# The last mixer's decayed sum: a scan on VectorE ahead of the output product, instead of a 128x128 decay matrix behind it

## The chip, the cores and the metric

The kernel runs on one core of one Trainium2 chip. The metric is the device time of one execution in microseconds (us), the lower the better. A measurement of this kernel can tell about 0.2% (7.4 us) from no change.

## What is computed

The program is a small language-model tower for 32 sequences of 128 tokens at width 256: a hashed token embedding, then four layers, each with a mixer ("attn") and a feed-forward part ("ffn"). The change lies in the mixer of the last layer alone:

```python
def _L3_attn_ref(x, in_proj_w, conv_w, conv_b, x_proj_w, dt_proj_w, dt_proj_b, A_log, D, out_proj_w):
    x_and_res = einsum('bsd,od->bso', x, in_proj_w)
    u, res = x_and_res[..., :512], x_and_res[..., 512:]
    u = causal_depthwise_conv(u, conv_w, taps=4) + conv_b
    delta = softplus(einsum('bsd,od->bso', u, dt_proj_w) + dt_proj_b)
    gated_u = u * sigmoid(delta)
    def step(state, u_t):                 # along the tokens of one sequence
        state = state * 0.9 + u_t * 0.1
        return (state, state)
    y = scan(step, 0, gated_u)
    return einsum('bsd,od->bso', y, out_proj_w) + res
```

The recurrence is linear, the same for every channel, and acts along tokens; the output product acts along channels. So the two can be done in either order, and the factor can stand anywhere.

## The kernel before

The program is written engine by engine, with no scheduler: each engine has its own list of instructions in the order of the code, and waits on semaphores. Between two parts of a layer, all engines meet (`end_stage`). The last mixer is stage 8. It works in 8 groups (`NG`) of 4 sequences, that is 512 tokens (`TOK`). Tokens lie along the partitions in the residual `H` and in `XN`; channels lie along the partitions, with 512 tokens in the free dimension, from `XT` on. All is fp32. Results of TensorE go to eight PSUM banks; a name such as `u0` or `w1` is one filling of one bank, `filled` waits for it, `stored` and `opened` wait until it has been read.

One group, TensorE (PE) first:

- PE transposes `XN` (fillings `xt0`, `xt1`, L265); ACT copies them to `XT` (L271).
- PE makes `u0` to `u3` (8 products of 512 columns with `WU3`). VectorE (DVE) copies each to `HT3` (L1575) and then does the convolution with 4 taps for each of the 4 channel tiles (L1581, 3 times L1584), every step waiting for the one before. The result is `UC`.
- PE does `outputs3` for the group before: `s` = `GU3` times `WO3` (16 products of 256 columns, tokens along the partitions), ACT copies `s` to `GS3` (L1029), then `w` = `XTR` times `WR3` (8 products, the `res` term) plus `DECAY` times `GS3` (4 products), accumulated in PSUM. `DECAY` is a 128x128 matrix with 0.05 times 0.9 to the power of the token distance.
- ACT copies `XT` to `XTR` (L1041) when `w1` is done.
- PE waits for `conv3_ready` and makes `d0` to `d3` (16 products of 512 columns with `WDT`). ACT takes the sigmoid (L1044), DVE gates (L1599) into `GU3`.
- DVE, between convolution and gating, adds `w` to the residual (L279) and normalises the next group (L233, L237, L239, POOL's L250, L244).

So `outputs3` of group g-1 stands on PE between `u` and `d` of group g. After the loop there is one more `outputs3` (stage `m3e`), for the last group, with nothing beside it. A product of fp32 numbers is two MATMUL records in the trace (so 16 products show as x32); a transpose is one. Lines L265, L271, L279 and L285 are helpers that other stages use too.

Of the kernel before, what the change touches and what calls it, by code (L numbers as in the profile page):

```python
# [16 lines left out]
P = 128  # L17
# [91 lines left out]
def fill_names(*parts):  # L109
    out = []  # L110
    for p in parts:
        if isinstance(p, tuple):
            out += [f"{p[0]}{i}" for i in range(p[1])]
        else:
            out += p if isinstance(p, list) else [p]
    return out


def build(nc, T, out, last_stage=99):
    ctx = ExitStack()  # L120
    with ctx:  # L121
# [8 lines left out]
        def signal(name, per):  # L130
            s = Signal(sem(name), per)
            signals.append(s)
            return s
# [18 lines left out]
        def cut(region, *shapes):  # L152

            at, views = 0, []
            for shape in shapes:
                n = int(np.prod(shape))
                v = region[:, at:at + n]
                if len(shape) == 2:
                    v = v.rearrange("p (a b) -> p a b", a=shape[0])
                elif len(shape) == 3:  # L160
                    v = v.rearrange("p (a b c) -> p a b c", a=shape[0], b=shape[1])
                views.append(v)
                at += n
            assert at <= region.shape[1], (at, region.shape)
            return views
# [29 lines left out]
        def filled(eng, st, name, g):  # L195

            b = st.bank(name)
            eng.wait_ge(bank_full[b], st.nth(name, g))
            return PS[:, b, :]
# [4 lines left out]
        def free(st, name):  # L204
            return bank_free[st.bank(name)]

        def read_by_pe(eng, st, name, g):

            eng.wait_ge(bank_full[st.bank(name)], st.nth(name, g))
# [19 lines left out]
        def ln_stats(v, group, n, mul=1.0, add=1e-5):  # L229
            v.wait_ge(xn_ready, n)  # L230
            v.wait_ge(rstd_ready, n)
            for j in range(GT):
                v.bn_stats(stats[:, j, :], H[:, group * GT + j, :]).then_inc(ln_chain, 1)  # L233
            v.wait_ge(ln_chain, n * 8 + 4)
            v.memset(small[:, 254:255], 0.0)
            for j in range(GT):
                v.bn_aggr(moments[:, j, :], stats[:, j, :]).then_inc(ln_chain, 1)  # L237
            v.wait_ge(ln_chain, n * 8 + 8)
            v.tensor_scalar(varb, moments[:, :, 1], mul, add, ALU.mult, ALU.add).then_inc(moments_ready, 1)  # L239
# [55 lines left out]
        def tokens(pe, st, prefix, g, X, W):  # L295

            for m in range(2):
                ps = opened(pe, st, f"{prefix}{m}", g)
                for j in range(2):
                    t = 2 * m + j  # L300
                    mm = matmuls(pe, ps[:, j * D:(j + 1) * D],
                                 [(X[:, k, t * P:(t + 1) * P], W[:, k, :]) for k in range(X.shape[1])])
                mm.then_inc(full(st, f"{prefix}{m}"), 1)
# [155 lines left out]
        silu_free = signal("silu_free", 4)  # L459


        m3 = fill.stage(fill_names(("xt", 2), ("u", 4), ("s", 2), ("w", 2), ("d", 4)), NG)
        m3e = fill.stage(fill_names(("s", 2), ("w", 2)), 1)
        WU3, WR3, WDT, WO3 = cut(regionB, (KD, INNER), (KD, D), (CI, INNER), (CI, D))
        HT3, UC, SG3, GU3, GS3, XTR = cut(rest, (CI, GT * PAD), (CI, TOK), (CI, TOK), (CI, TOK), (GT, D), (KD, TOK))
        xtr_ready, zeros3 = signal("xtr_ready", 1), sem("zeros3")
        HT3 = HT3.rearrange("p c (s t) -> p c s t", s=GT)
        V3 = stat1[:, 220:244]
# [1 line left out]
        pads3 = sem("pads3")  # L470
        sig3_ready, gated3 = signal("sig3_ready", CI), signal("gated3", CI)
        conv3_ready = signal("conv3_ready", CI)


        mr = fill.stage(fill_names(("xt", 2), "l"), NG)
# [175 lines left out]
        def _(pool):  # L651
# [99 lines left out]

            pool.memset(regionA[:, 0:2304], 0.0).then_inc(zeros_ready, 1)
            ln_rstd(pool, 54)
            pool.memset(GU3, 0.0).then_inc(zeros3, 1)
            pool.memset(XTR, 0.0).then_inc(zeros3, 1)
            with pool.Fori(0, NG) as g:
                ln_rstd(pool, g + 55)
# [42 lines left out]
        def _(act):  # L800
# [223 lines left out]
            end_stage(act, 7)  # L1024


            def store_s(st, g):
                for m in range(2):
                    act.activation(GS3[:, 2 * m:2 * m + 2, :],  # L1029
                                   filled(act, st, f"s{m}", g).rearrange("p (a b) -> p a b", a=2), ACT.Copy) \  # L1030
                       .then_inc(free(st, f"s{m}"), 1)

            with act.Fori(0, NG) as g:
                act.wait_ge(xtr_ready.sem, xtr_ready.at(g - 1, 1))
                store_xt(act, m3, g, "u3")
                read_by_pe(act, m3, "w1", g - 1)
                store_s(m3, g)
                read_by_pe(act, m3, "w1", g)
                stored(act, m3, "xt1", g)
                act.wait_ge(zeros3, 2)  # L1040
                act.activation(XTR, XT, ACT.Copy).then_inc(xtr_ready.sem, 1)  # L1041
                for m in range(CI):
                    act.wait_ge(gated3.sem, gated3.at(g - 1, m + 1))
                    act.activation(SG3[:, m, :], filled(act, m3, f"d{m}", g), ACT.Sigmoid, bias=DTB3[:, m:m + 1]) \  # L1044
                       .then_inc(free(m3, f"d{m}"), 1)
            store_s(m3e, 0)
            end_stage(act, 8)


# [30 lines left out]
        def _(v):  # L1080
# [224 lines left out]
            def step(ins):  # L1305
                ch.did(ins)
                ch.wait()
# [257 lines left out]
            v.wait_ge(w_loaded[7], 80)  # L1565
            v.memset(HT3[:, :, :, 0:TAPS - 1], 0.0).then_inc(pads3, 1)
            step(v.tensor_scalar(DTB3, V3[:, 4:8], -float(np.log(2.0)), None, ALU.add))
            ln_stats(v, 0, 54)
            ln_apply(v, 0, 54)
            v.wait_ge(pads3, 1)  # L1570
            with v.Fori(0, NG) as g:
                ch.loop(g, 12, NG)
                read_by_pe(v, m3, "d3", g - 1)
                for m in range(CI):
                    v.tensor_copy(HT3[:, m, :, TAPS - 1:PAD],  # L1575
                                  filled(v, m3, f"u{m}", g).rearrange("p (s t) -> p s t", s=GT)) \
                     .then_inc(free(m3, f"u{m}"), 1)
                for m in range(CI):
                    stored(v, m3, f"u{m}", g)
                    uc = UC[:, m, :].rearrange("p (s t) -> p s t", s=GT)  # L1580
                    step(v.tensor_scalar(uc, HT3[:, m, :, 0:P], V3[:, 8 + 4 * m:9 + 4 * m], V3[:, m:m + 1], ALU.mult,  # L1581
                                         ALU.add))
                    for t in range(1, TAPS):
                        ins = v.scalar_tensor_tensor(out=uc, in0=HT3[:, m, :, t:t + P],  # L1584
                                                     scalar=V3[:, 8 + 4 * m + t:9 + 4 * m + t], in1=uc, op0=ALU.mult,
                                                     op1=ALU.add)
                        if t < TAPS - 1:
                            step(ins)
                    ins.then_inc(conv3_ready.sem, 1)
                v.wait_ge(conv3_ready.sem, conv3_ready.at(g, CI))  # L1590
                residual(v, m3, g, "w", (g + (NG - 1)) % NG)
                nxt = (g + 1) % NG
                read_by_pe(v, m3, "xt1", g)
                ln_stats(v, nxt, g + 55)
                ln_apply(v, nxt, g + 55)
                read_by_pe(v, m3, "s1", g)
                for m in range(CI):
                    stored(v, m3, f"d{m}", g)
                    v.scalar_tensor_tensor(out=GU3[:, m, :], in0=SG3[:, m, :], scalar=1.0, in1=UC[:, m, :], op0=ALU.add,  # L1599
                                           op1=ALU.mult).then_inc(gated3.sem, 1)  # L1600
                ch.end()
            residual(v, m3e, 0, "w", NG - 1)
            end_stage(v, 8)
# [116 lines left out]
        def _(pe):  # L1720
# [350 lines left out]
            pe.wait_ge(w_loaded[7], 80)  # L2071
            def outputs3(st, g, group):

                pe.wait_ge(gated3.sem, gated3.at(group, CI))
                tokens(pe, st, "s", g, GU3, WO3)
                pe.wait_ge(xtr_ready.sem, xtr_ready.at(group, 1))
                for m in range(2):
                    stored(pe, st, f"s{m}", g)
                for m in range(2):
                    ps = opened(pe, st, f"w{m}", g)  # L2080
                    for j in range(2):
                        t = 2 * m + j
                        mm = matmuls(pe, ps[:, j * D:(j + 1) * D],
                                     [(XTR[:, k, t * P:(t + 1) * P], WR3[:, k, :]) for k in range(KD)] +
                                     [(DECAY, GS3[:, t, :])])
                    mm.then_inc(full(st, f"w{m}"), 1)

            pe.wait_ge(zeros3, 2)
            with pe.Fori(0, NG) as g:
                transpose_xn(pe, m3, g, g + 54)  # L2090
# [127 lines left out]
```

## Time and profile before

| | |
|---|---|
| median of 3 runs | 3722.81 us (3720.38 to 3724.45) |
| the profiled execution's own span | 4013.0 us |
| stage 8 in it | about 3175 to 3552 us |
| one group of stage 8 | 44.0 us (3343.33 to 3387.33 us) |
| PE busy over the span | 3182.1 us, 79% |
| VectorE busy | 2060.8 us, 51% |
| granted TensorE clock, mean | 0.780 |

The profile is one execution taken by the hardware profiler. A timeline row has the start in us from the span's start, the busy time in us, the engine, the line, the operation, what it writes and reads, and in brackets how long the engine had been idle and who ended that. The granted clock is a share of the full 2.4 GHz; 0.50 is the lower of the two levels, 1.2 GHz.

### The profile page before, as it was taken

What the parts mean: (1) busy time and instruction counts of PE and PEld (TensorE: products, weight loads), DVE (VectorE), ACT (ScalarE), POOL (GpSimd) and SP (SyncE); (2) the same over time, 40 slices, a digit from 0 to 9 for tenths busy, and PEclk for the clock granted to TensorE, in tenths of its full rate; (3) what the DMA queues carried; (4) which work ended last, traced back from release to release, by engine and by line L of the source; (5) the groups of instructions that cost most, each with busy time, mean ns of one, the idle gap of its engine ahead of it and who ended that gap; (6) DMA issues with size and microseconds to landing.
All of it is one profiled execution on the core that took longest, in us unless ns stands there. A gap on an engine that the chain in (4) does not pass through costs nothing. (4 is left out here: it accounts for less than half of the span.)

```text
span 4013.0 us, 39433 instructions
## 1 busy us (share of the span) xinstructions
PE 3182.1 (79%) x11754; PEld 1797.1 (45%) x11755; DVE 2060.8 (51%) x3868; ACT 892.8 (22%) x1670; POOL 458.4 (11%) x417
## 2 busy tenths in 40 slices
PE   1279999978999989997086888887888799971994
PEld 0145555554545444333063444444555444550562
DVE  1165665753333343466944557566878644543112
ACT  0133333401000010134661312311111122120221
POOL 7710010110000000000002211210000000003003
PEclk9578888878888888888577778877777788865786
DMA  2100000010000000000000000000000300021113
GB/s 45 43 1 0 0 0 0 0 56 15 0 0 0 0 11 0 0 0 0 0 0 22 0 0 0 0 0 24 0 0 0 132 0 0 0 75 41 49 55 103
DMA packets 67668, 67.46 MB, mean 17 GB/s; under 512 B 26352, under 2 KB 57482, under 8 KB 66996
## 3 DMA queue, kind: packets, MB, share of 16 engines
q1 hardware_dynamic: 53988, 45.43, 3.7%
q0 software_dynamic: 7168, 15.74, 1.5%
q10 hardware_dynamic: 6480, 5.90, 0.4%
q8 instruction: 15, 0.25, 0.0%
q14 instruction: 17, 0.14, 0.0%
HBM read 46.86 MB, written 20.19 MB: 17 GB/s over the span
## 5 line engine op out<-in xcount | busy, mean ns | idle before, releaser
L285 PE MATMUL ps<-work,weights_b 128*128 128x512 f32 x1552 | 817.2, 693 | 37.8 <-ACT work L271 24.3
L285 PEld LDWEIGHTS ps<-work,weights_b 128*128 128x128 f32 x1552 | 316.3, 206 | 501.5 <-issue 481.4
L285 PE MATMUL ps<-weights_b,work 128*128 128x256 f32 x1792 | 492.2, 440 | 43.3 <-issue 13.0
L285 PEld LDWEIGHTS ps<-weights_b,work 128*128 128x128 f32 x1792 | 371.9, 210 | 162.9 <-issue 57.8
L285 PE MATMUL ps<-work,weights_a 128*128 128x512 f32 x768 | 390.6, 677 | 17.4 <-ACT work L271 17.4
L285 PE MATMUL ps<-work 128*128 128x352 f32 (+1 forms) x968 | 332.4, 505 | 17.9 <-DMA weights_a<-l_fbias 10.2
L250 POOL TENSOR_TENSOR small<-small 128x4 f32<-128x4 f32 x72 | 72.6, 1008 | 2080.5 <-DVE small L239 2072.1
L285 PEld LDWEIGHTS ps<-work,weights_a 128*128 128x128 f32 x768 | 151.8, 199 | 245.2 <-issue 245.2
L285 PEld LDWEIGHTS ps<-work 128*128 128x128 f32 x968 | 200.7, 216 | 132.6 <-issue 79.6
L285 PE MATMUL ps<-weights_a,work 128*128 128x256 f32 (+1 forms) x448 | 114.1, 416 | 151.0 <-ACT work L945 131.6
L271 ACT ACTIVATE work<-ps 128x512 f32<-128x512 f32 x144 | 80.6, 596 | 627.0 <-PE ps L265 626.8
L265 PE MATMUL ps<-consts,work 128*128 128x128 f32 x584 | 102.8, 334 | 113.9 <-DVE work L244 73.1
L1493 DVE TENSOR_TENSOR_SCAN work<-ps,work 128x512 f32<-128x512 f32 x128 | 152.2, 1209 | 50.7 <-PE ps L1952 50.7
L279 DVE TENSOR_TENSOR residual<-ps,residual 128x512 f32 (+1 forms) x86 | 58.7, 689 | 223.7 <-PE ps L285 221.6
L285 PEld LDWEIGHTS ps<-weights_a,work 128*128 128x128 f32 x448 | 92.6, 240 | 173.3 <-issue 157.3
L244 DVE TENSOR_SCALAR work<-residual,small 128x256 f32 (+1 forms) x288 | 127.2, 504 | 67.4 <-POOL small L250 67.4
L265 PEld LDWEIGHTS ps<-consts,work 128*128 128x128 f32 x584 | 85.3, 168 | 146.0 <-issue 128.8
L1764 PE MATMUL ps<-work 128*128 128x512 f32 x256 | 150.5, 673 | 0.0
L1943 PE MATMUL ps<-work 128*128 128x512 f32 x256 | 144.3, 717 | 0.0
L1728 PE MATMUL ps<-consts,work 128*112 128x128 f32 x32 | 8.8, 430 | 163.8 <-DVE work L1109 163.8
L1347 DVE TENSOR_REDUCE stat<-ps 128x512 f32 x96 | 66.3, 691 | 131.0 <-PE ps L285 131.0
L685 POOL DMA_INDIRECT work<-emb,work x128 | 121.4, 948 | 39.3 <-issue 38.3
(320 smaller groups left out, 4206.7 us busy)
## 6 DMA issues: line engine op xcount, KB each, us to landing
work<-w SPq DMA_DIRECT2D x28, 512.0 KB, 8.8
weights_b<-expert_rows SPq DMA_DIRECT2D x48, 128.0 KB, 2.1
expert_rows<-weights_a SPq DMA_DIRECT2D x5, 1152.0 KB, 17.2
expert_outputs<-weights_b ACTq DMA_DIRECT2D x45, 128.0 KB, 1.7
out<-residual SPq DMA_DIRECT2D x8, 512.0 KB, 3.2
work<-emb,work POOLq DMA_INDIRECT x128, 2.5
weights_b<-l_in SPq DMA_DIRECT2D x1, 1024.0 KB, 7.5
weights_b<-l_out SPq DMA_DIRECT2D x2, 512.0 KB, 6.6
```

The source lines that it names most:

```text
L244: ins = v.tensor_scalar(XN[:, j, :] if dst is None else dst[:, j, :], H[:, group * GT + j, :], moments[:, j, 0:1], rstd[:, j:j + 1], ALU.s ...
L250: pool.tensor_tensor(rstd, varb, minus_half, ALU.pow).then_inc(rstd_ready, 1)
L265: mm = pe.transpose(ps[:, j * P:(j + 1) * P], XN[:, j, k * P:(k + 1) * P], IDENT)
L271: act.activation(XT[:, k, :], filled(act, st, f"xt{k}", g), ACT.Copy) \
L279: v.tensor_tensor(h, ps.rearrange("p (a b) -> p a b", a=2), h, ALU.add) \
L285: mm = pe.matmul(out_ap, w, x, start=(i == 0), stop=(i == len(pairs) - 1))
L685: pool.indirect_dma_start(E4[:, s, 4 * j + h, :], None, T["emb"], bass.IndirectOffsetOnAxis(INDEX[:, s, h, j:j + 1], 0)).then_inc(rows_gat ...
L1347: v.tensor_reduce(MAX1[:, bass.ds(i * 48 + g * C1 + m, 1)], filled(v, f1a, f"{f}{m}", g), AX.X, ALU.max, apply_absolute_value=True).then_i ...
L1493: v.tensor_tensor_scan(DD[:, 4 * (b % 2) + i, :], filled(v, l2, f"x{b}_{i}", g), STARTS, 0.0, ALU.mult, ALU.add).then_inc(free(l2, f"x{b}_ ...
L1728: mm = pe.transpose(ps[0:HASH, j * P:(j + 1) * P], E1[:, j, :], IDENT)
L1764: pe.matmul(ps, QT[:, m, b * P:(b + 1) * P], KB[:, m, :, b * P:(b + 1) * P], start=False, stop=True).then_inc(full(a0, f"s{b}_{m}"), 1)
L1943: pe.matmul(ps.rearrange("p (r t) -> p r t", r=4), VT2[:, m, b * P:(b + 1) * P], QD[:, m, :, b * P:(b + 1) * P], start=True, stop=True) \
```

## The change

The scan replaces the matrix. DVE, after gating a group, runs four `tensor_tensor_scan` instructions (one for each channel tile, 128 partitions by 512 tokens): state = `KEEP` times state plus `GU3`, written to `YS3`. `KEEP` is 0.9 everywhere and 0 at the first token of each sequence, which resets the state. The factor 0.05 (0.1, and the halving that the gating already relied on) is multiplied into `WO3` once, ahead of the loop. PE's `outputs3` now accumulates `XTR` times `WR3` and `YS3` times `WO3` straight into `w`: 6 products for each token tile, where there were 4 for `s` and 3 for `w`. The fillings `s0`, `s1`, the buffer `GS3`, ACT's copies `store_s` and their waits are gone. With two names fewer, the fillings `w` and `d` move to other banks. Ahead of the loop VectorE has six new instructions (two memsets of `KEEP`, four scalings of `WO3`).

```diff
-        m3 = fill.stage(fill_names(("xt", 2), ("u", 4), ("s", 2), ("w", 2), ("d", 4)), NG)
-        m3e = fill.stage(fill_names(("s", 2), ("w", 2)), 1)
+        m3 = fill.stage(fill_names(("xt", 2), ("u", 4), ("w", 2), ("d", 4)), NG)
+        m3e = fill.stage(fill_names(("w", 2)), 1)
...
-            pool.memset(GU3, 0.0).then_inc(zeros3, 1)
+            pool.memset(YS3, 0.0).then_inc(zeros3, 1)
...
-            def store_s(st, g):
-                for m in range(2):
-                    act.activation(GS3[:, 2 * m:2 * m + 2, :],
-                                   filled(act, st, f"s{m}", g).rearrange("p (a b) -> p a b", a=2), ACT.Copy) \
-                       .then_inc(free(st, f"s{m}"), 1)
...
-                read_by_pe(act, m3, "w1", g - 1)
-                store_s(m3, g)
                 read_by_pe(act, m3, "w1", g)
...
+            v.memset(KEEP[:, :, 1:P], 0.9).then_inc(keep3, 1)
+            v.memset(KEEP[:, :, 0:1], 0.0).then_inc(keep3, 1)
+            for c in range(CI):
+                v.tensor_scalar(WO3[:, c, :], WO3[:, c, :], 0.05, None, ALU.mult).then_inc(keep3, 1)
             ln_stats(v, 0, 54)
             ln_apply(v, 0, 54)
             v.wait_ge(pads3, 1)
+            v.wait_ge(keep3, 2 + CI)
+            v.wait_ge(zeros3, 2)
...
-                read_by_pe(v, m3, "s1", g)
                 for m in range(CI):
                     stored(v, m3, f"d{m}", g)
                     v.scalar_tensor_tensor(out=GU3[:, m, :], in0=SG3[:, m, :], scalar=1.0, in1=UC[:, m, :], op0=ALU.add,
                                            op1=ALU.mult).then_inc(gated3.sem, 1)
+                read_by_pe(v, m3, "w1", g)
+                for m in range(CI):
+                    v.wait_ge(gated3.sem, gated3.at(g, m + 1))
+                    v.tensor_tensor_scan(YS3[:, m, :], KEEP.rearrange("p s t -> p (s t)"), GU3[:, m, :], 0.0, ALU.mult,
+                                         ALU.add).then_inc(scanned3.sem, 1)
...
-                pe.wait_ge(gated3.sem, gated3.at(group, CI))
-                tokens(pe, st, "s", g, GU3, WO3)
+                pe.wait_ge(scanned3.sem, scanned3.at(group, CI))
                 pe.wait_ge(xtr_ready.sem, xtr_ready.at(group, 1))
-                for m in range(2):
-                    stored(pe, st, f"s{m}", g)
                 for m in range(2):
                     ps = opened(pe, st, f"w{m}", g)
                     for j in range(2):
                         t = 2 * m + j
                         mm = matmuls(pe, ps[:, j * D:(j + 1) * D],
                                      [(XTR[:, k, t * P:(t + 1) * P], WR3[:, k, :]) for k in range(KD)] +
-                                     [(DECAY, GS3[:, t, :])])
+                                     [(YS3[:, c, t * P:(t + 1) * P], WO3[:, c, :]) for c in range(CI)])
```

PE in the loop of stage 8, from `outputs3` to the first products of `d`, before (L2074 is the wait for the gated group, `consts` is `DECAY`, L2095 the wait for the convolution):

```order
L2074 ISA
L192 REGISTER_ALU
L285 MATMUL ps<-weights_b,work 128x256 x16
L2076 REGISTER_ALU
L226 REGISTER_ALU
L285 MATMUL ps<-weights_b,work 128x256 x2
L285 MATMUL ps<-work,consts 128x256
...
L2095 ISA
L192 REGISTER_ALU
L285 MATMUL ps<-work,weights_b 128x512 x4
```

and with the change (L2078 is the wait for the scans, L2097 the one for the convolution):

```order
L2078 ISA
L2079 REGISTER_ALU
L192 REGISTER_ALU
L285 MATMUL ps<-weights_b,work 128x256 x24
L2097 ISA
L285 MATMUL ps<-work,weights_b 128x512 x8
```

The 16 products, the wait for ACT and the 12 products have become 24 products in one row, with no wait inside.

VectorE at the end of the loop's body, from the normalisation to the branch, before (L1599 is the gating):

```order
L244 TENSOR_SCALAR work<-residual,small 128x256 x4
L209 REGISTER_ALU
L226 REGISTER_ALU
L1599 SCALAR_TENSOR_TENSOR work<-work 128x512
L226 REGISTER_ALU
L1599 SCALAR_TENSOR_TENSOR work<-work 128x512
L226 REGISTER_ALU
L1599 SCALAR_TENSOR_TENSOR work<-work 128x512 x2
L1571 REGISTER_ALU
L1571 COMPARE_AND_BRANCH
```

and with the change (L1598 gates, L1603 is the scan, which this list names by the form of its instruction):

```order
L1598 SCALAR_TENSOR_TENSOR work<-work 128x512
L1602 REGISTER_ALU
L1603 SCALAR_TENSOR_TENSOR work<-work 128x512
L1602 REGISTER_ALU
L1603 SCALAR_TENSOR_TENSOR work<-work 128x512
L1602 REGISTER_ALU
L1603 SCALAR_TENSOR_TENSOR work<-work 128x512 x2
L1571 REGISTER_ALU
L1571 COMPARE_AND_BRANCH
```

The four scans stand between the last gating of a group and the first copy of `u0` of the next one.

VectorE ahead of the loop, with the change (before, L1561's counterpart is followed by BN_STATS at once):

```order
L1561 TENSOR_SCALAR stat<-stat 128x4
L1562 MEMSET work 128x4x127
L1563 MEMSET work 128x4
L1565 TENSOR_SCALAR weights_b<-weights_b 128x256 x4
L233 BN_STATS small<-residual 128x6 x4
```

The six new instructions stand ahead of the first group's statistics.

## Rows read from the trace of the kernel before

**Rows 1.** The page: span, busy time of the engines.

```profile
span 4013.0 us, 39433 instructions
PE 3182.1 (79%) x11754; PEld 1797.1 (45%) x11755; DVE 2060.8 (51%) x3868; ACT 892.8 (22%) x1670; POOL 458.4 (11%) x417
```

**Rows 2.** Timeline of PE over one group: u, s, w (first part), d, transposes, u.

```profile
3362.91 9.63 PE L285 MATMUL ps<-work,weights_b 128*128 128x512 f32 x16 [2.35 <-ACT work L271]
3372.35 8.19 PE L285 MATMUL ps<-weights_b,work 128*128 128x256 f32 x32
3381.28 1.22 PE L285 MATMUL ps<-weights_b,work 128*128 128x256 f32 x4 [0.73 <-issue]
...
3387.33 16.22 PE L285 MATMUL ps<-work,weights_b 128*128 128x512 f32 x32
3403.39 1.18 PE L265 MATMUL ps<-consts,work 128*128 128x128 f32 x8
```

**Rows 3.** Timeline of VectorE over the same group: gating, copies, convolution, residual.

```profile
3360.32 0.69 DVE L1599 SCALAR_TENSOR_TENSOR work<-work 128x512 f32<-128x512 f32 x1 [3.32 <-ACT work L1044]
3366.06 0.69 DVE L1575 COPY work<-ps 128x512 f32<-128x512 f32 x1 [5.05 <-PE ps L285]
...
3372.58 0.69 DVE L1575 COPY work<-ps 128x512 f32<-128x512 f32 x1 [1.33 <-PE ps L285]
3373.19 0.54 DVE L1581 TENSOR_SCALAR work<-work,stat 128x512 f32<-128x512 f32 x1
...
3382.23 2.33 DVE L1584 SCALAR_TENSOR_TENSOR work<-work,stat 128x512 f32<-128x512 f32 x3
3384.86 0.69 DVE L279 TENSOR_TENSOR residual<-ps,residual 128x512 f32 x1 [0.31 <-DVE work L1584]
3387.66 0.69 DVE L279 TENSOR_TENSOR residual<-ps,residual 128x512 f32 x1 [2.10 <-PE ps L285]
```

**Rows 4.** VectorE's scans of an earlier stage: their group, and two in a row.

```profile
L1493 DVE TENSOR_TENSOR_SCAN work<-ps,work 128x512 f32<-128x512 f32 x128 | 152.2, 1209 | 50.7 <-PE ps L1952 50.7
2175.08 2.34 DVE L1493 TENSOR_TENSOR_SCAN work<-ps,work 128x512 f32<-128x512 f32 x2 [6.31 <-PE ps L1952]
```

**Rows 5.** Weight loads between products of 512 columns, at the start and later.

```profile
3188.98 0.33 PEld L285 LDWEIGHTS ps<-work,weights_b 128*128 128x128 f32 x1 [0.52 <-issue]
3213.19 0.19 PEld L285 LDWEIGHTS ps<-work,weights_b 128*128 128x128 f32 x1 [0.30 <-issue]
```

**Rows 6.** Stretches of 2 us: stretch, length, busy PE, PEld, DVE, ACT, POOL, granted clock.

```profile
3363.00:3365.00 2.00, 2.00 (x4) 0.80 (x5) 0.00 (x0) 0.00 (x0) 0.00 (x0) 0.62 0.00 0
3365.00:3367.00 2.00, 2.00 (x4) 0.97 (x3) 0.69 (x1) 0.00 (x0) 0.00 (x0) 0.50 0.00 0
3367.00:3369.00 2.00, 2.00 (x5) 0.75 (x5) 0.43 (x1) 0.00 (x0) 0.00 (x0) 0.83 0.00 0
```

**Rows 7.** A shorter idle of PE in an earlier stage, and the clock behind it.

```profile
2850.88 1.29 PE L265 MATMUL ps<-consts,work 128*128 128x128 f32 x8 [1.76 <-DVE work L1541]
2851.00:2853.00 2.00, 1.17 (x8) 0.81 (x8) 1.85 (x5) 1.17 (x2) 0.00 (x0) 0.62 0.00 0
2853.00:2855.00 2.00, 1.96 (x4) 1.22 (x5) 1.90 (x4) 0.00 (x0) 0.00 (x0) 0.50 0.00 0
```

**Rows 8.** Ahead of the loop: VectorE's start; a scaling in place, a long memset, elsewhere.

```profile
3177.28 1.41 DVE L233 BATCH_NORM_STATS2 small<-residual 128x6 f32<-128x256 f32 x4
L1194 DVE TENSOR_SCALAR weights_b<-weights_b,small 128x256 f32<-128x256 f32 x4 | 1.1, 344 | 0.0
L1529 DVE MEMSET work<- 128x1408 f32 x1 | 1.2, 1232 | 6.1 <-PE ps L2014 6.1
```

**Rows 9.** Behind the loop: the last gating, s, w, the last residual.

```profile
3535.03 0.69 DVE L1599 SCALAR_TENSOR_TENSOR work<-work 128x512 f32<-128x512 f32 x1 [3.29 <-ACT work L1044]
3535.78 8.24 PE L285 MATMUL ps<-weights_b,work 128*128 128x256 f32 x32 [1.50 <-DVE work L1599]
3544.90 1.19 PE L285 MATMUL ps<-weights_b,work 128*128 128x256 f32 x4 [0.89 <-ACT work L1029]
3551.16 0.69 DVE L279 TENSOR_TENSOR residual<-ps,residual 128x512 f32<-128x512 f32 x1 [2.31 <-PE ps L285]
```

More of the change, by code:

```diff
@@ L459, in build @@
         silu_free = signal("silu_free", 4)
-        m3 = fill.stage(fill_names(("xt", 2), ("u", 4), ("s", 2), ("w", 2), ("d", 4)), NG)
-        m3e = fill.stage(fill_names(("s", 2), ("w", 2)), 1)
+        m3 = fill.stage(fill_names(("xt", 2), ("u", 4), ("w", 2), ("d", 4)), NG)
+        m3e = fill.stage(fill_names(("w", 2)), 1)
         WU3, WR3, WDT, WO3 = cut(regionB, (KD, INNER), (KD, D), (CI, INNER), (CI, D))
-        HT3, UC, SG3, GU3, GS3, XTR = cut(rest, (CI, GT * PAD), (CI, TOK), (CI, TOK), (CI, TOK), (GT, D), (KD, TOK))
+        HT3, UC, SG3, GU3, YS3, XTR, KEEP = cut(rest, (CI, GT * PAD), (CI, TOK), (CI, TOK), (CI, TOK), (CI, TOK),
+                                                (KD, TOK), (GT, P))
         xtr_ready, zeros3 = signal("xtr_ready", 1), sem("zeros3")
@@ L472, in build @@
         conv3_ready = signal("conv3_ready", CI)
+        scanned3 = signal("scanned3", CI)
+        keep3 = sem("keep3")
         mr = fill.stage(fill_names(("xt", 2), "l"), NG)
@@ L1045, in _ @@
                        .then_inc(free(m3, f"d{m}"), 1)
-            store_s(m3e, 0)
             end_stage(act, 8)
@@ L2084, in outputs3 @@
                                      [(XTR[:, k, t * P:(t + 1) * P], WR3[:, k, :]) for k in range(KD)] +
-                                     [(DECAY, GS3[:, t, :])])
+                                     [(YS3[:, c, t * P:(t + 1) * P], WO3[:, c, :]) for c in range(CI)])
                     mm.then_inc(full(st, f"w{m}"), 1)
+            pe.wait_ge(keep3, 2 + CI)
             pe.wait_ge(zeros3, 2)
```

## The prediction, made before the changed kernel had run

> **What bounds the kernel now.** I read the page first, then the timelines of PE and VectorE over one group of stage 8, then the granted clock in short stretches. The page gives a span of 4013.0 us with PE busy for 3182.1 [rows 1]. In stage 8 the timeline of PE is nearly closed: u from 3362.91, s from 3372.35, w from 3381.28, d from 3387.33, transposes from 3403.39, with only two holes of size, 2.35 us ahead of u (it waits for ACT's copies, and behind them for the last sigmoid) and 0.73 us between s and w (it waits for ACT's copy of s) [rows 2]. VectorE is the second chain: the copy of u3 starts at 3372.58, the convolution ends at 3382.23 + 2.33 = 3384.56 [rows 3]. PE would have waited for that, but is itself busy with s and w until 3387.33. So PE sets the pace, and VectorE's convolution stands only 2.7 us behind it.
>
> **Which clock.** PE's speed matters here, since the change trades PE time against a fixed VectorE chain. Weight loads between 512-column records follow each other every 0.33 + 0.52 = 0.85 us at the start of the stage and every 0.19 + 0.30 = 0.49 us later [rows 5]; the granted clock of the later stretches is 0.85 of full, that of the slow ones 0.50 [rows 6], and 0.85 us x 0.50 = 0.43 us = 0.50 us x 0.85. So a record of 512 columns takes 0.427 us divided by the granted clock, one of 256 columns half of that: 0.251 us at 0.85 (32 of them are the 8.03 us of s), and by the same law 0.213 us at full clock, an estimate from these rows. The profile never shows more than 0.85 in a dense stretch. But the timed executions took 3722.8 us, 290 less than the profiled one. If they too had run at 0.85, these 290 us would have to come out of the 4013 - 3182 = 831 us in which PE is not busy, a third of it. At full clock PE's busy time could shrink by up to 0.15 x 3182 = 477 us, and 290 of that is what is left when other engines limit part of the stages. I take it as 8 to 2 that the timed executions run at about full clock. The sum is therefore made twice, against the profile's own span (clock 0.85) and for the timed runs (clock 1).
>
> **PE's part in the loop.** s and w were 16 + 12 products, 56 records; they become 24 products, 48 records. Before, from the end of u to d: 56 records and 0.90 us of hole (3381.28 - 3372.35 - 8.03). At 0.85 this is 14.06 + 0.90 = 14.96, as the rows have it (3387.33 - 3372.35 = 14.98). At full clock it is 11.95 + 0.90 = 12.85. After: 48 records, 12.05 us or 10.24 us. The convolution's side does not depend on PE's clock: 0.23 us from the end of u to the copy, 11.98 us of copy and convolution, 0.06 us to PE, 12.27 us in all. So d starts at the later of the two: 12.27 us in both cases, set by VectorE. The gain is 2.7 us for each of the 8 groups at 0.85 (21.6 us), but only 0.6 us at full clock (4.8 us). The removed records would be worth 2.6 us of hole and products; at full clock the convolution gives only 0.6 of it. ACT's copies L1029 cost nothing else: ACT waits 13 us ahead of them.
>
> **The scans in the loop.** A scan of 128x512 took 1.209 us, two in a row 2.34, so 1.13 us each in a row and 4.6 us for four [rows 4]; those read PSUM, these read SBUF, for which no scan stands in the trace. From both sides: 0.54 us, the plain 128x512 instruction L1581, and 2.4 us, twice the scan's row; I take 1.13. They stand between the last gating (ends at 3361.01) and the copy of u0 at 3366.06, in front of which VectorE idles 5.05 us [rows 3]. At 0.85 they end at 3365.7 and delay nothing. At full clock u0 comes about 1 us earlier and its copy is late by that, but the copy of u3, on which the convolution's end rests, is four records of 0.427 us behind each of the others, and leaves the scans room: it starts about 10.6 us after the end of d, the last gating ends 1.6 us after it, three copies take 1.8, so some 7 us are left for four scans; they would cost only from 1.8 us each. PE's w waits for them too, but starts 4 us (full clock) to 7 us (3372.35 against 3365.7) after they end. The new waits of VectorE on w1, zeros3 and its own gating are for things long done.
>
> **Ahead of the loop.** Six instructions in front of the first statistics, on the path, since the other engines wait for XN. Four scalings of 128x256: the same kind, in place, took 1.1 us for four [rows 8]. A memset of 508 elements at 1232 ns for 1408 is 0.45 us, the small one 0.1. Together 1.7 us (bounds 1.2 and 2.5). By the Trainium skill (VectorE: DVE Perf Modes, "Mode 2x_2P") an fp32 tensor_scalar within SBUF runs at two elements a cycle; the row of L1194, 344 ns for 256 elements, agrees, while L1581 at 540 ns for 512 does not; by the slower pace the term would be 0.3 us more.
>
> **Behind the loop.** The last group's scans have no cover. Before, the gating ended at 3535.72, s began at 3535.78, and the residual at 3551.16 [rows 9]. Now the first scan can start as the gating ends, and w starts 3 x 1.13 + 1.21 = 4.5 us later than s did. PE then has been idle for 6 us instead of 1.50, and comes back at the lower clock, as at the start of the stage (0.85 us spacing from 3187 on, for some 5.7 us). Price of a stretch of 3.4 us at 0.50: in rows 6 the clocks 0.62, 0.50, 0.83 cost (0.23 + 0.35 + 0.02) x 2 / 0.85 = 1.4 us at 0.85, and half of 3.4 = 1.7 us against full clock. I take 1.9 and 2.3 for the tail. So at 0.85: 4.5 + 12.05 + 0.2 + 1.9 - 15.4 = +3.3 us. At full clock: 4.5 + 10.24 + 2.3 - 12.85 = +4.2 us.
>
> **A new hole and the clock.** At full clock w ends 10.24 us after u and d starts at 12.27, so PE now idles some 1.9 us there, where it idled 0.9 between s and w. A hole of 2.35 us ahead of u is followed by a fall to 0.50 in 5 of 7 groups of this stage, as at 3363 us [rows 6], where the 16 records of u take 9.44 us [rows 2] and not 8.03; a hole of 1.76 us in an earlier stage too [rows 7]; the 1.50 us of rows 9 not (32 records in 8.24 us behind it, the pace of 0.85). So 1.9 us is near the edge. Each fall costs 1.7 us in d, which PE limits. I take three of eight groups: +5.1 us (bounds 0 and 13.6). By the Trainium skill (TensorE: Matmul & The Clock Gate, "HAM oscillation") only longer gaps of PE than these bring the clock down; by that rule this term is nothing, and the case is the second one below. The trace is against it: 1.76 us did it.
>
> **Sums.** Timed runs: -4.8 + 1.7 + 4.2 + 5.1 = +6.2 us, 3729. Profile at 0.85: -21.6 + 1.7 + 3.3 = -16.6 us, 3996 of 4013.
>
> **Rivals.**
> (a) *Convolution takes over, clock falls in a few groups* (forecast, 45%): 3729, own range 3725 to 3734.
> (b) *The same without a fall of the clock* (24%): -4.8 + 1.7 + 4.2 = +1.1, 3724. For it: the hole is only a little longer than 1.50 us. Against: rows 7.
> (c) *The timed runs have the profile's clock* (18%): -16.6, 3706, with 3703 to 3710 for the tail and the start. For it: it is the only clock that the profile shows. Against: the 290 us.
> (d) *Slower: the clock falls in nearly every group* (10%). Place: PE's wait for the convolution ahead of d. Price 1.7 us each; it decides from five of eight groups on; all eight give +1.1 + 13.6 = +14.7, 3738.
> (e) *The scan from SBUF costs 2.4 us* (3%): the copy of u3 is 2.5 us late in each group, +20, 3745.
>
> **How the numbers follow.** Predicted is (a). From 3704 to 3739 all of (a), (b), (d) and most of (c) are in; (e) and the edges are left out. What a measurement can tell from no change is 7.4 us, 0.2%. Faster by more: (c) and a little, 0.20. Slower by more: (d), (e) and the upper part of (a), 0.33. Within: 0.47.
>
> **What would show it.** In the profile after: about 41.3 us for a group instead of 44.0 if its clock is again 0.85; PE's row of d with an idle of 0.1 to 0.3 us (at 0.85) or near 2 us (at full clock), released by VectorE's L1584 counterpart; four scans of 1.2 us right behind the last gating; six instructions of 1.7 us ahead of the first statistics; PE idle for 6 us ahead of the last w, and a granted clock of 0.50 behind it. Wrong would be: d starting as soon as w ends, scans well over 1.8 us, or a time beyond 1% either way, for which no term here is large enough.

## The result: 0.24% slower, and a profile at full clock

| | changed kernel | kernel before |
|---|---|---|
| median, 10 runs each | 3729.97 us (3724.5 to 3731.05) | 3720.47 us (3714.64 to 3724.45) |
| ratio | 1.0024, 95% interval 1.0016 to 1.0033 | |
| profiled execution's span | 3728.6 us, mean clock 0.892 | 4013.0 us, mean clock 0.780 [rows 1] |

The forecast was 3729.0 us with a range of 3704 to 3739. Against the median of the runs beside it the kernel lost 9.5 us, where +6.2 was forecast: the forecast was added to 3722.8 us, the median of three runs, and the ten runs beside the changed kernel gave 3720.5, so part of its nearness is chance.

The first thing in the profile after is the clock. The profiled execution was timed at 3730.83 us, 0.9 us above the median (its span, first to last instruction, is 3728.6 us), so here the profile shows what is timed. The page, span and busy time, to be read against [rows 1]:

```profile
span 3728.6 us, 39294 instructions
PE 2816.7 (76%) x11682; PEld 1708.5 (46%) x11683; DVE 2095.2 (56%) x3906; ACT 879.3 (24%) x1652; POOL 458.6 (12%) x417
```

Timeline of PE over two groups of stage 8 in the changed kernel: the first row is u, then w (now 48 records), d, the transposes, and so on, against [rows 2]:

```profile
3054.63 8.65 PE L285 MATMUL ps<-work,weights_b 128*128 128x512 f32 x16 [2.48 <-ACT work L271]
3063.12 10.52 PE L285 MATMUL ps<-weights_b,work 128*128 128x256 f32 x48
3075.34 14.00 PE L285 MATMUL ps<-work,weights_b 128*128 128x512 f32 x32 [1.70 <-DVE work L1584]
3089.17 1.04 PE L265 MATMUL ps<-consts,work 128*128 128x128 f32 x8
3092.70 7.13 PE L285 MATMUL ps<-work,weights_b 128*128 128x512 f32 x16 [2.48 <-ACT work L271]
3099.66 10.52 PE L285 MATMUL ps<-weights_b,work 128*128 128x256 f32 x48
3111.88 14.00 PE L285 MATMUL ps<-work,weights_b 128*128 128x512 f32 x32 [1.70 <-DVE work L1584]
```

Two things are to be seen. PE is idle 1.70 us ahead of every d, released by VectorE's convolution (L1584): the bound in front of d has moved from PE to VectorE, as forecast. And u takes 7.13 us in one group but 8.65 in the other. The granted clock in d of the first group, and then behind the hole ahead of u, in the group of 3016 us (the column before the last two is the clock):

```profile
3000.00:3002.00 2.00, 2.00 (x6) 0.94 (x5) 1.96 (x7) 0.00 (x0) 0.00 (x0) 1.00 0.00 0
...
3014.00:3016.00 2.00, 0.00 (x0) 0.00 (x0) 2.00 (x3) 1.99 (x3) 0.00 (x0) 1.00 0.00 0
3016.00:3018.00 2.00, 1.62 (x3) 0.73 (x4) 2.00 (x3) 0.15 (x1) 0.00 (x0) 0.69 0.00 0
3018.00:3020.00 2.00, 2.00 (x4) 0.90 (x3) 1.10 (x2) 0.00 (x0) 0.00 (x0) 0.50 0.00 0
3020.00:3022.00 2.00, 2.00 (x5) 0.76 (x4) 0.73 (x2) 0.00 (x0) 0.00 (x0) 0.95 0.00 0
```

Dense stretches of this stage are granted 1.00, where the profile before had 0.85, and the fall goes to 0.50, the level of 1.2 GHz. VectorE in the next group (u at 3054.63 us), last gating, scans, copies of u0 and u3, convolution and residual, against [rows 3]:

```profile
3052.03 0.69 DVE L1598 SCALAR_TENSOR_TENSOR work<-work 128x512 f32<-128x512 f32 x1 [2.74 <-ACT work L1039]
3052.64 4.56 DVE L1603 TENSOR_TENSOR_SCAN work<-work 128x512 f32<-128x512 f32 x4
3058.17 0.69 DVE L1575 COPY work<-ps 128x512 f32<-128x512 f32 x1 [0.97 <-PE ps L285]
...
3063.32 0.69 DVE L1575 COPY work<-ps 128x512 f32<-128x512 f32 x1 [1.02 <-PE ps L285]
...
3072.95 2.33 DVE L1584 SCALAR_TENSOR_TENSOR work<-work,stat 128x512 f32<-128x512 f32 x3
3075.59 0.69 DVE L279 TENSOR_TENSOR residual<-ps,residual 128x512 f32 x1 [0.31 <-DVE work L1584]
```

Four scans take 4.56 us, and in this group, whose u is slow, VectorE still waits 0.97 us for u0 behind them. In the next group, whose u is not slow, the copy of u0 follows the scans at once, at 3095.19 us, but VectorE waits again for u1 (0.58 us), u2 and u3 (1.03 us at 3099.86). The convolution's end rests on the copy of u3, so the scans delay nothing that counts.

### The profile page after: what moved, and what is told of

Same layout as the page of the kernel before. It is cut to its first block and busy times, and to the rows that moved or that the text cites. A ratio compares the mean times of both kernels' runs of the same rounds, so it can differ in the third digit from the quotient of the medians.

```text
span 3728.6 us, 39294 instructions
## 1 busy us (share of the span) xinstructions
PE 2816.7 (76%) x11682; PEld 1708.5 (46%) x11683; DVE 2095.2 (56%) x3906; ACT 879.3 (24%) x1652; POOL 458.6 (12%) x417
## 5 line engine op out<-in xcount | busy, mean ns | idle before, releaser
L285 PE MATMUL ps<-work,weights_b 128*128 128x512 f32 x1552 | 701.6, 610 | 53.2 <-ACT work L271 26.4
L285 PEld LDWEIGHTS ps<-work,weights_b 128*128 128x128 f32 x1552 | 299.6, 195 | 425.0 <-issue 389.6
L285 PE MATMUL ps<-weights_b,work 128*128 128x256 f32 x1792 | 429.7, 402 | 41.6 <-DVE work L1492 10.6
L285 PEld LDWEIGHTS ps<-weights_b,work 128*128 128x128 f32 x1792 | 360.0, 203 | 114.9 <-issue 44.1
L285 PE MATMUL ps<-work,weights_a 128*128 128x512 f32 x768 | 338.3, 601 | 26.1 <-ACT work L271 26.1
L285 PE MATMUL ps<-work 128*128 128x352 f32 (+1 forms) x968 | 309.7, 477 | 17.7 <-DMA weights_a<-l_fbias 9.5
L285 PE MATMUL ps<-weights_a,work 128*128 128x256 f32 (+1 forms) x448 | 103.3, 387 | 153.2 <-ACT work L948 133.4
L1947 PE MATMUL ps<-work 128*128 128x512 f32 x256 | 136.3, 676 | 3.9 <-ACT work L971 3.9
L1768 PE MATMUL ps<-work 128*128 128x512 f32 x256 | 130.7, 592 | 0.0
```

Source lines behind the costliest of these rows:

```text
L285: mm = pe.matmul(out_ap, w, x, start=(i == 0), stop=(i == len(pairs) - 1))
L1768: pe.matmul(ps, QT[:, m, b * P:(b + 1) * P], KB[:, m, :, b * P:(b + 1) * P], start=False, stop=True).then_inc(full(a0, f"s{b}_{m}"), 1)
L1947: pe.matmul(ps.rearrange("p (r t) -> p r t", r=4), VT2[:, m, b * P:(b + 1) * P], QD[:, m, :, b * P:(b + 1) * P], start=True, stop=True) \
```

## Experiments

### The kernel before, unchanged, for a trace at full clock

The profile on which the prediction rests had a clock of 0.85. So the kernel before was profiled again. A group whose u takes over 8 us instead of 7.13 is called slow below; groups are counted from 1.

> The kernel before, unchanged, for a trace at the clock that the profile of the changed kernel showed (1.0 in dense stretches). Theory A (stage 8 itself): start of the loop 1.3 us earlier than in the changed kernel, each group 0.7 us longer (PE goes from s to w to d without waiting for VectorE, about 12.95 us from the end of u to d against 12.22), the tail 3.7 us shorter, and the clock falls ahead of u in fewer groups than the 5 of 7 of the changed kernel; that would make the 9.5 us. Theory B (elsewhere): stage 8 is within 3 us of the changed one, and the 9.5 us lie in a later stage.

Measured: 3720.68 us (3716.58 to 3723.89), ratio 1.0001 (0.999 to 1.0011); profiled span 3719.0 us, clock 0.878. Timeline of PE over one group (u, s, first part of w, d, transposes, then u and s of the next), and over a later u:

```profile
3051.65 7.13 PE L285 MATMUL ps<-work,weights_b 128*128 128x512 f32 x16 [2.48 <-ACT work L271]
3058.62 7.07 PE L285 MATMUL ps<-weights_b,work 128*128 128x256 f32 x32
3066.42 1.10 PE L285 MATMUL ps<-weights_b,work 128*128 128x256 f32 x4 [0.73 <-issue]
...
3071.68 13.90 PE L285 MATMUL ps<-work,weights_b 128*128 128x512 f32 x32
3085.41 1.04 PE L265 MATMUL ps<-consts,work 128*128 128x128 f32 x8
3088.93 7.13 PE L285 MATMUL ps<-work,weights_b 128*128 128x512 f32 x16 [2.48 <-ACT work L271]
...
3163.49 8.65 PE L285 MATMUL ps<-work,weights_b 128*128 128x512 f32 x16 [2.48 <-ACT work L271]
```

A group is 37.28 us (3051.65 to 3088.93), where the changed kernel's is 36.54 without a fall of the clock (3092.70 to 3129.24). The hole ahead of u is the same 2.48 us in both. But here the clock fell behind it in 1 of 7 groups (the one at 3163.49), in the changed kernel in 5 of 7 (rows of u of 8.65 to 8.83 us). The two traces, span for span:

| piece | changed minus before |
|---|---|
| up to the start of stage 8 | +0.3 |
| start: first statistics 3.27 against 1.91 us after L1561/L1567 | +1.4 |
| eight groups, 36.54 against 37.28 | -5.9 |
| falls ahead of u: 3 x 1.70 + 1.52 + 1.57 = 8.2 against one of 1.52 | +6.7 |
| first group: its u 9.85 against 8.83 us | +1.0 |
| behind the last d: 34.45 against 30.89 us to the next stage's transposes | +3.6 |
| from there to the end | +2.5 |
| sum; the spans differ by 9.6 | +9.6 |

Theory A holds for 6.8 of the 9.6 us (start, groups, falls, first group, tail). The last 2.5 us lie in later stages; in the thirteen traces at full clock that piece took 414.8 to 418.2 us with the matrix of decays and 415.8 to 417.5 with the scan, so it may be no part of the change. It was not settled. The piece ahead of stage 8 moves as well, in kernels that are the same up to there: the first u came at 2977.12 us in the changed kernel's trace, but at 2970.69, 2970.64 and 2973.11 in the traces of three variants below (scans right behind their gatings, convolution behind its copy, longer group), whose profiled executions were 4.4 to 5.0 us faster than the medians of their kernels. So stage 8 is compared piece by piece, and not by spans. That w and d lie in other PSUM banks was not tried by itself; the pieces inside the stage leave nothing over for it.

### Scans right behind their gatings

```diff
+                read_by_pe(v, m3, "w1", g)
                 for m in range(CI):
                     stored(v, m3, f"d{m}", g)
                     v.scalar_tensor_tensor(out=GU3[:, m, :], ...
-                read_by_pe(v, m3, "w1", g)
-                for m in range(CI):
                     v.wait_ge(gated3.sem, gated3.at(g, m + 1))
                     v.tensor_tensor_scan(YS3[:, m, :], ...
```

> The changed kernel with each scan right behind its own gating instead of four scans behind the last gating. Theory: VectorE's work in front of u0 is hidden in the loop, so the loop does not change; the tail loses three scans, 3.4 us. About 3726 us. Rival (scans in the loop cost something): each group gets shorter by up to 1 us, 3718 us or less.

Measured: 3726.17 us (3721.2 to 3727.69), 3.8 less than the changed kernel. PE's idle ahead of the last w fell from 5.99 to 2.76 us. From the start of the first u to the start of the last d the trace has 285.93 us, against 285.91, with slow u's in the same 5 of 7 groups; from the last d to the next stage's transposes 44.89, against 48.29. The scans cost in the tail alone.

### Convolution of a tile right behind its copy

```diff
                 for m in range(CI):
                     v.tensor_copy(HT3[:, m, :, TAPS - 1:PAD], ...
...
-                for m in range(CI):
                     stored(v, m3, f"u{m}", g)
```

> The changed kernel with the convolution of a channel tile right behind its copy, instead of four copies and then four convolutions. Theory (the convolution's chain sets the start of d): the chain ends some 2 to 3 us earlier, PE's hole of 1.70 us ahead of d closes, each group 1.6 us shorter: -13 us, about 3717. Rival (PE's hole is not worth anything, since the next wait ends at the same time): unchanged, 3730.

Measured: 3708.28 us (3703.87 to 3708.73), ratio to the kernel before 0.9965 (0.9951 to 0.9979); 21.7 us less than the changed kernel, more than the 13 expected. Timeline of PE in that kernel over one group, w, d and the next u:

```profile
3049.49 10.52 PE L285 MATMUL ps<-weights_b,work 128*128 128x256 f32 x48
3059.85 13.90 PE L285 MATMUL ps<-work,weights_b 128*128 128x512 f32 x32
3073.59 1.04 PE L265 MATMUL ps<-consts,work 128*128 128x128 f32 x8
3077.11 7.13 PE L285 MATMUL ps<-work,weights_b 128*128 128x512 f32 x16 [2.48 <-ACT work L271]
```

d follows w with no idle; a group is 34.58 us (3042.53 to 3077.11), 1.96 us less: the hole of 1.70, and 0.26 us that went with it (0.10 of it in d itself, the rest between the rows of w and d). Eight of these are 15.7 us. The clock fell in 2 of 7 groups instead of 5, 4.8 us less. That makes 20.5 of the 21.7 us. So the convolution's chain did set the group's length, by the size of the hole and no more; the expectation had left the falls out, and took 1.6 us for a group.

### The same edit in the kernel before

> The kernel before (matrix of decays) with the convolution of a tile right behind its copy. Theory: there PE, not the convolution, sets the start of d, so nothing is gained by itself: 37.28 us for a group as before, within 3 us of 3720.5. Rival: it gains as it did in the changed kernel, 3708 or less; then the scan has no part in the gain.

Measured: 3721.14 us (3718.52 to 3723.56), ratio 1.0004 (0.9994 to 1.0014), groups of 37.28 us. With the matrix of decays PE is the bound and the shorter chain of VectorE brings nothing. The edit gains only together with the change, and the change only together with the edit.

### Filling PE's hole ahead of u, in both kernels

`keep_warm` adds eight products of 512 columns in bf16 to PE's work; nothing reads their result.

```diff
                 transpose_xn(pe, m3, g, g + 54)
+                keep_warm(pe, opened(pe, m3, "u0", g), 8)
                 for k in range(KD):
                     stored(pe, m3, f"xt{k}", g)
```

> The changed kernel with 8 products of 512 columns in bf16 (identity by identity, into a bank that u0 then overwrites) in PE's hole of 2.48 us ahead of u: added work whose result is not used. Theory: the clock no longer falls ahead of u, which costs 1.5 to 1.7 us in each of 5 groups: -8 us, about 3722. Rival (the fall is not bound to this hole): 3730 or more.

> The kernel before with 8 products of 512 columns in bf16 (result not used) in PE's hole of 2.48 us ahead of u, as in the run of the changed kernel with the same (3719.7). No fall of the clock ahead of u in either, so the difference of the two is the change alone: start +1.4, tail +3.6, first group up to +1, eight groups of 36.54 against 37.28 -5.9, in sum 0. Theory: 3719, equal to the changed kernel's 3719.7 within 2 us. Rival (the loop as such got slower, clock or not): 3712 or less.

Measured: changed kernel 3719.67 us (3715.31 to 3722.19), kernel before 3718.94 us (3713.49 to 3720.71). No u was slow in either, the first group's included. So the falls ahead of u, and the slow first u, were worth 10.3 us in the changed kernel and some 2 in the kernel before; the expectation of 3722 had left the first u out. Without them the two kernels are 0.7 us apart. Eight groups of 36.39 against 37.12 us give -5.8; against that stand the start (+1.4), the tail (+3.0), 1.0 us because the added products ahead of the first u were themselves slower in the changed kernel (3.46 against 2.44 us), and +1.0 behind the stage, in part balanced by 0.8 us ahead of it. By their spans, 3716.6 and 3716.9 us, the two traces are level.

### Filling PE's hole ahead of d

```diff
+                keep_warm(pe, opened(pe, m3, "d0", g), 7)
                 pe.wait_ge(conv3_ready.sem, conv3_ready.at(g, CI))
```

> The changed kernel with 7 products of 512 columns in bf16 (identity by identity, result not used) in PE's hole of 1.70 us ahead of d, 1.5 us of it. The group stays 36.54 us long. Theory P: the falls of the clock ahead of u depend on where that hole comes in time, so on the length of a group, and not on the hole ahead of d: again 5 of 7 groups, about 3730. Rival H: the hole ahead of d adds to the one ahead of u and brings the clock down: with it filled 0 or 1 falls, about 3723.

Measured: 3729.67 us (3721.08 to 3733.35). Timeline of PE, w, the added products, d:

```profile
3061.92 10.52 PE L285 MATMUL ps<-weights_b,work 128*128 128x256 f32 x48
3072.28 1.67 PE L256 MATMUL ps<-identb 128*128 128x512 bf16 x7
3074.14 14.00 PE L285 MATMUL ps<-work,weights_b 128*128 128x512 f32 x32 [0.19 <-DVE work L1584]
```

Again u took 8.65 to 8.82 us in the same 5 of 7 groups. So an idle PE ahead of d is not what brought the falls, and 1.67 us of added work on PE in each group cost nothing: PE was off the path there.

### A group as long as before

```diff
+                    if m == 3:
+                        v.scalar_tensor_tensor(out=EXTRA[:, 0, :]..., in0=HT3[:, m, :, 0:P], ..., in1=HT3[:, m, :, 1:1 + P], ...)
```

> The changed kernel with one more instruction of 0.75 us (result not used) in the convolution's chain, which sets the start of d: each group 0.75 us longer, 37.3 us, the length of a group of the kernel before. Theory P (how many groups see the clock fall ahead of u depends on the length of a group): 1 fall in 7 as in the kernel before, which pays for it: +6 -6.5, 3729 to 3730. Rival (falls belong to the new order of work): 5 in 7 still, 3736.

Measured: 3734.34 us (3729.87 to 3737.4). Timeline of PE, two groups' d and u:

```profile
3146.19 15.53 PE L285 MATMUL ps<-work,weights_b 128*128 128x512 f32 x32 [2.36 <-DVE work L1588]
...
3165.07 8.83 PE L285 MATMUL ps<-work,weights_b 128*128 128x512 f32 x16 [2.48 <-ACT work L271]
...
3225.51 14.00 PE L285 MATMUL ps<-work,weights_b 128*128 128x512 f32 x32 [2.36 <-DVE work L1588]
...
3242.87 7.13 PE L285 MATMUL ps<-work,weights_b 128*128 128x512 f32 x16 [2.48 <-ACT work L271]
```

A group without a fall is now 37.21 us, and u was slow in 1 of 7 groups, as in the kernel before, not in 5. The total misses the 3729 to 3730 expected by at least 4.3 us for a reason that the expectation did not have: the hole ahead of d had grown to 2.36 us, and there the clock fell in 3 of 8 groups (d of 15.53 to 15.70 us instead of 14.00), together 4.9 us. From the first u to the last d the trace has 289.61 us, 3.7 more than the changed kernel's 285.91: eight groups longer by 0.67 (+5.3), four falls fewer ahead of u (-6.5), three in d (+4.9). The experiment moved two things at once, the length of a group and the hole ahead of d.

### Two of the four scans twice

> The changed kernel with the first two of the four scans done twice (the second result goes to a buffer of its own): 2.3 us more of VectorE behind the last gating of each group. Theory (there is room of 7 us for scans in front of u's last copy, and four take 4.6): the loop does not change, the tail gets 2.3 us longer, 3732. Rival (scans in the loop are paid for): 8 x 2.3 more, 3748.

Measured: 3732.6 us (3728.81 to 3735.07), 2.6 more than the changed kernel. The hole ahead of d stayed 1.70 us, and u was slow in the same 5 of 7 groups; PE's idle ahead of the last w grew from 5.99 to 8.22. There is room for six scans where four are needed.

### All three edits, and then the transposes

The kernel with all three takes the two edits above and one at the start: the six instructions on `KEEP` and `WO3` go behind `ln_apply(v, 0, 54)`, where VectorE waits for PE, with PE's wait for them moved into `outputs3`.

> The changed kernel with a scan right behind each gating, the convolution of a tile right behind its copy, and the six instructions on KEEP and WO3 behind the first normalisation instead of ahead of it. If the three costs are independent: -21.7 (convolution) -3.8 (tail) -1.4 (start) from 3730, about 3703. If VectorE is then the bound in front of u0, less: about 3708.

Measured: 3699.99 us (3699.06 to 3701.0), ratio 0.9947 (0.9931 to 0.9964). The gains add up, and 3 us more.

Then the hole ahead of u itself. It is ACT's: last sigmoid, a table load of 1.28 us, two copies. The transposes of the next group move between d2 and d3, and VectorE copies them to `XT`:

```diff
+            transpose_xn(pe, m3p, 0, 54)
...
             with pe.Fori(0, NG) as g:
-                transpose_xn(pe, m3, g, g + 54)
                 for k in range(KD):
-                    stored(pe, m3, f"xt{k}", g)
+                    stored(pe, m3, f"xt{k}", g - 1)
...
-                channels(pe, m3, "d", g, WDT, UC, CI)
+                for m in range(CI):
+                    if m == 3:
+                        transpose_xn(pe, m3, g, g + 55)
+                    ...
```

> As the kernel with all three, and in addition the transposes of the next group stand between d2 and d3 on PE and their copies to XT are made by VectorE instead of ACT, so that the hole of 2.48 us ahead of u (and 1.04 us of transposes' wait) goes. Theory (PE is then the bound with 32.2 us for a group instead of 34.6, and has no hole): 8 x 2.4 + 2 falls x 1.6 = -22, about 3681. Rival (VectorE, with two copies more, becomes the bound): a gain of under 10 us, 3693 or more.

Measured: 3681.09 us (3680.62 to 3681.67), ratio to the kernel before 0.9896 (0.9879 to 0.9912). Timeline of PE over one group: d0 to d2, transposes, d3 and u in one row, w:

```profile
3057.51 10.49 PE L285 MATMUL ps<-work,weights_b 128*128 128x512 f32 x24
3067.84 1.04 PE L265 MATMUL ps<-consts,work 128*128 128x128 f32 x8
3068.71 10.47 PE L285 MATMUL ps<-work,weights_b 128*128 128x512 f32 x24
3079.01 10.52 PE L285 MATMUL ps<-weights_b,work 128*128 128x256 f32 x48
3089.37 10.49 PE L285 MATMUL ps<-work,weights_b 128*128 128x512 f32 x24
```

PE has no idle left in the loop; a group is 31.86 us, and only the first group's u is slow. The same rearrangement with the matrix of decays:

> The kernel before (matrix of decays) with the two rearrangements of the loop that made the changed kernel fast: convolution of a tile right behind its copy, and the transposes of the next group between d2 and d3 with copies by VectorE. Theory (PE is the bound in both, so the removed products and the hole between s and w count in full): a group of 31.9 + 1.7 + 0.9 = 34.5 us, 20 us behind the 3681.1 of the changed kernel in this form, less 4.6 us for its longer tail or so: 3697 to 3701. Rival (the scan is worth nothing here either): 3683 or less.

Measured: 3705.43 us (3704.5 to 3708.07), ratio 0.996 (0.9946 to 0.9974). Timeline of PE over its group, d3 and u, s, then d0 to d2 behind w:

```profile
3043.03 10.46 PE L285 MATMUL ps<-work,weights_b 128*128 128x512 f32 x24
3053.33 7.07 PE L285 MATMUL ps<-weights_b,work 128*128 128x256 f32 x32
...
3066.55 10.46 PE L285 MATMUL ps<-work,weights_b 128*128 128x512 f32 x24
...
3077.72 10.46 PE L285 MATMUL ps<-work,weights_b 128*128 128x512 f32 x24
```

A group is 34.69 us, 2.83 more than with the scan: 8 records of 0.215 us, the wait of 0.87 us for ACT between s and w, and 0.2 us around that wait. That is the worth of the scan where PE is the bound: 8 x 2.83 = 22.6 of the 24.3 us between these two kernels. The 3697 to 3701 expected were missed by 4.4 us. The expectation took off 4.6 us for the longer tail of the kernel with the scan, but its form here has the scans behind their gatings: from the last products of the loop to the next stage's transposes the two traces have 34.41 us (matrix) and 34.35 us (scan).

## Why the prediction was right, point by point

- **Which clock.** Right. From a profile at 0.85 and timed runs 290 us faster it was argued that these run at full clock. The profile after and the second one of the kernel before show 1.00 in dense stretches and agree with the timed medians within 2 us. That was argued at 8 to 2, not known. The estimate of 0.213 us for a record of 256 columns was 0.216 (10.36 us for 48). Without this step the forecast would have been 3706, faster where the kernel is slower.
- **The convolution takes over.** Right. A hole of 1.9 us ahead of d was forecast, 1.70 came, released by L1584. The gain for a group was 0.74 us (37.28 to 36.54, without a fall), where 0.6 was forecast.
- **The scans.** 4.56 us for four, 4.6 forecast; covered in the loop, as the doubled scans show. Rival (e) falls: a scan from SBUF takes 1.198 us (the middle of 32), one from PSUM 1.209 [rows 4].
- **The start.** +1.4 us, forecast 1.7. The scalings took 0.9 us for four, a little faster than L1194 in [rows 8]. The prediction read two elements a cycle out of the 344 ns of L1194's row; one row can't show that, as it has a fixed part too. Two lengths can: in the second trace of the kernel before, fp32 instructions of one kind (L1318) took 452 ns for 560 elements and 694 for 1024, 0.52 ns an element.

VectorE ahead of the loop in the changed kernel, the six instructions and the first statistics:

```profile
2966.08 0.48 DVE L1562 MEMSET work<- 128x508 f32 x1 [0.17 <-DVE stat L1561]
2966.49 0.28 DVE L1565 TENSOR_SCALAR weights_b<-weights_b 128x256 f32<-128x256 f32 x1
2966.51 0.06 DVE L1563 MEMSET work<- 128x4 f32 x1
2966.69 0.69 DVE L1565 TENSOR_SCALAR weights_b<-weights_b 128x256 f32<-128x256 f32 x3
2967.30 1.40 DVE L233 BATCH_NORM_STATS2 small<-residual 128x6 f32<-128x256 f32 x4
```

- **The tail.** +3.6 us, forecast 4.2: +3.3 up to the last residual and 0.3 behind it. w started 4.5 us later behind the last gating, as forecast (the sum written there, 3 x 1.13 + 1.21, is 4.60). The slow clock cost w 1.8 us (12.29 instead of 10.52), not 2.3. And for the kernel before, the prediction set 12.85 us from the start of s to the last residual, which is its value for the end of u to d inside the loop; the trace has 13.52. Behind the loop, changed kernel, the last w on PE and the last two residuals on VectorE; then the last residual of the kernel before at full clock:

```profile
3283.01 12.29 PE L285 MATMUL ps<-weights_b,work 128*128 128x256 f32 x48 [5.99 <-DVE work L1603]
3290.17 0.69 DVE L279 TENSOR_TENSOR residual<-ps,residual 128x512 f32<-128x512 f32 x1 [7.21 <-PE ps L285]
3295.35 0.69 DVE L279 TENSOR_TENSOR residual<-ps,residual 128x512 f32<-128x512 f32 x1 [4.49 <-PE ps L285]
```

```profile
3274.25 0.69 DVE L1599 SCALAR_TENSOR_TENSOR work<-work 128x512 f32<-128x512 f32 x1 [2.74 <-ACT work L1044]
3288.51 0.69 DVE L279 TENSOR_TENSOR residual<-ps,residual 128x512 f32<-128x512 f32 x1 [1.90 <-PE ps L285]
```

The idle of 6 us and the slow w behind it are both there.

- **The falls of the clock: wrong step, near size by luck.** The prediction put three falls, 5.1 us, into d, behind the new hole, and took those ahead of u as the same before and after. There was none in d in eight groups. The falls ahead of u went from 1 to 5 of 7, 6.7 us, and the first group's u, slow in both, cost 1.0 us more. So rival (b), no fall behind the new hole, describes d, and its sum was +1.1 us, 3724; that the forecast of +6.2 came nearer to the measured +9.5 rests on one wrong term standing in for another of like size. What failed is the assumption that an unchanged hole keeps its falls. The hole of 2.48 us ahead of u is the same in both kernels.
- **What decides on the falls is not shown.** The runs speak for the length of a group and its place in time, and against the hole ahead of d. Four kernels with groups of 36.54 us (the changed one, scans behind their gatings, doubled scans, filled hole ahead of d) had slow u's in the same five groups; two with 37.28 us (the kernel before, and with its convolution rearranged) in the same single one; the changed kernel made longer, 37.21 us, in that one too. But two kernels with 34.58 us had two slow u's each in different groups, 5 and 8 in one, 2 and 6 in the other, so the length alone doesn't tell which; and the run with the longer group had changed the hole ahead of d as well.
- **The rule on the clock.** The Trainium skill (TensorE: Matmul & The Clock Gate, "HAM oscillation") asks for longer gaps than those of the loop before the clock comes down. The runs disagree: behind idles of 2.48 us it fell to 0.50 in 1 to 5 of 7 groups, behind 2.36 us in 3 of 8. Behind 1.70 us ahead of d it did not, in 8 of 8. Nor is there a length above which it falls and below which it doesn't: in an earlier stage it fell behind 1.76 us, in the slow profile [rows 7] and in 7 of 7 places in each of the traces at full clock of the two kernels, while 2.48 us passed without a fall in 6 of 7 groups of the kernel before. One of the seven in the changed kernel's trace, PE's row and the clock behind it:

```profile
2845.12 1.09 PE L265 MATMUL ps<-consts,work 128*128 128x128 f32 x8 [1.76 <-DVE work L1535]
2846.50:2848.00 1.50, 0.82 (x2) 0.57 (x3) 1.43 (x3) 0.40 (x1) 0.00 (x0) 0.50 0.00 0
```

## What to carry to other kernels

Work taken from the engine that is busiest is worth only the distance to the next chain that ends at the same wait: here 0.74 us of 2.6, until the convolution was interleaved with its copies. Ask before such a change what is second at that wait, at the clock of the timed runs and not of one profile, and shorten both together; and cost what stands ahead of and behind the loop, since at eight groups two uncovered ends, 5.0 us together, took most of the 5.9 us that the groups gained. A short idle of PE can cost something beyond its own length, by the clock behind it: filling the one ahead of u with unused products gave 10.3 us here. The better cure was to remove it by the order of the work, which together with the other edits gave 3681 us.

## What was not expected of the hardware

- One kernel's profiles came at two clocks: 0.85 in dense stretches with a span of 4013.0 us, and 1.00 with 3719.0 us. Every timed run of it went with the second; why the first was slow is not known.
- An idle of PE of unchanged length was followed by a fall of the clock in 1 of 7 groups in one kernel and in 5 of 7 in another, whose groups were 0.74 us shorter; 1.76 us in an earlier stage was, in 7 of 7.
- Behind a wait of 1.70 us on VectorE, d itself took 0.1 us longer (14.00 against 13.90 us for 32 records).
